# A fused decoder kernel: the barrier between loop bodies taken out, two semaphore sets in turn, and a new order of the steps

## The chip, the cores and the metric

One core of a Trainium2 chip runs the whole program. The metric is device time in microseconds for one launch, lower is better. The kernel before takes 6212.32 us (median of three runs, 6191.55 to 6227.75). The engines are PE (TensorE, matrix products), DVE (VectorE), ACT (ScalarE), POOL (GpSimd) and SP (SyncE, which here issues all DMAs).

## What is computed

Thirty-two sequences of 256 tokens by 256 features go through two decoder layers, each sequence on its own. Layer 0 is causal attention with 16 heads of 32, a cross step in the mLSTM form (gates, running sum and running maximum along the tokens, a decay matrix, weighted values, a normalisation per head), and a routed feed-forward of 16 columns of 64 neurons. Layer 1 is a Mamba step (a scan along the tokens), cross attention with 16 heads of 16, and a small attention over the tokens that a gate picks. Every step adds its input and normalises.

```python
x   = layernorm(x + attention(x))            # attn0_*
x   = layernorm(x + mlstm(x, ctx))           # mlstm_*
y   = layernorm(x + proj(onehot * gelu(x @ W_cols)) * p) ; x = layernorm(x + y)   # ffn0_*
# Mamba: 512 channels, 16 states
h_t = exp(dt_t * A) * h_(t-1) + dt_t * B_t * x_t ;  y_t = sum_n h_t * C_t         # mamba_*
x   = layernorm(x + out_proj((y + D * xc) * silu(z)))
x   = layernorm(x + cross_attention(x, ctx, mask))                                # xattn_*
x   = layernorm(x + g * attention(top half of the tokens by gate g))              # moe_*
```

## The kernel before

The work of one sequence is cut into three stages: FIRST (attention, mLSTM, feed-forward), SECOND (the front of Mamba and scan units 0 to 7) and THIRD (units 8 to 15, the rest of Mamba, cross attention, the gated attention). A loop body works on three sequences at once: FIRST of sequence b, the parts of SECOND and THIRD of b-1 and b-2. There are 34 bodies: two shorter ones that fill the pipeline, 30 full ones in a loop, two shorter ones that empty it.

A stage is a list of named steps, and the table ORDER gives one order for all of them. Every engine walks through the same list and issues its own share of each step, so the order on an engine is fixed by hand and an engine that waits holds back everything behind it. A step ends in semaphore increments and others wait on counts.

The names used later: `attn0_s`, `attn0_t`, `attn0_o` are scores, transposed weights and weighted values of attention, `attn0_out` and `attn0_ln` its projection and normalisation; `mlstm_p` and `mlstm_o` are the products of the mLSTM step; `xattn_*` is cross attention; `moe_gate`, `moe_rank`, `moe_pick`, `moe_qkv` choose the tokens and project them; `ffn0_c` are the column products with their Gelu, `ffn0_m` the one-hot masks. A scan unit is four steps: `mamba_m` (DVE product, line 1338), `mamba_u` (ACT exponentials, line 1022, then the DVE scan, line 1345), `mamba_c` (DVE product, line 1351) and `mamba_s` (PE sum, line 652). `mamba_y` takes four summed units.

PSUM is a ring of seven banks, filled in the order of the steps; class Ring works out which release a fill must wait for. The counts of all semaphores begin at zero in each body. That is what the barrier is for: at the end of a body every engine drains and increments `arrived`; SP waits for the four of them and for its DMAs, clears the whole range of semaphores (line 399) and increments `go`, on which all engines wait before the next body. Lines 1639 and 1669 of SP issue the next x and the output.

The lines at the seam, for the DVE:

```python
with nc.Fori(2, NB, engines=(dve.engine,), hint_back_edge=True) as b:
    run(ORDER)
    dve.drain().then_inc(arrived, 1)
    dve.wait_ge(go, b + 2)
```

## Time and profile before

| | |
|---|---|
| runs of the kernel | 6191.55, 6212.32, 6227.75 us |
| the profiled execution | 6190.16 us, span of its instructions 6188.4 us |
| busy in the span | PE 82%, DVE 77%, ACT 64%, POOL 4% |
| mean granted clock of PE | 0.898 of full |
| seams between bodies | 33, a clear at each |

The span is the time from the first to the last instruction; 1.8 us lie around it. An engine's busy time says how much it has to do, not what it waited for. Within a body the engines differ in load from stretch to stretch, so stretches are looked at apart. DMA moves 51 GB/s on average and its 16 engines are busy 18.5% of the span.

### The profile page before, as it was taken

The page shows a single profiled execution, that of the slowest core. Times are in us where ns is not written, and L with a number is a line of the kernel's source. Part 1 is how long each engine was busy: PE and PEld are TensorE (multiplying, and loading weights), DVE is VectorE, ACT ScalarE, POOL GpSimd, SP SyncE. Part 2 cuts the span into 40 slices and gives each one's busy share as a digit, 9 for nine tenths or more (in the row PEclk, how much of TensorE's full clock was granted, in tenths as well). Part 3 has the DMA queues.
Part 4 walks back from the last instruction along what each step waited for, and adds up shares of the span by engine and source line. Part 5 has one row for each costly group of instructions (what it writes and reads, how often), then busy time and mean ns, then how long its engine had stood idle before and what let it go on. Part 6 is the DMA issues. An engine that isn't in the chain of part 4 may idle for free.

```text
span 6188.4 us, 107237 instructions
## 1 busy us (share of the span) xinstructions
PE 5103.1 (82%) x40130; PEld 3560.3 (58%) x40130; DVE 4734.8 (77%) x7338; ACT 3976.0 (64%) x9347; POOL 248.2 (4%) x239
## 2 busy tenths in 40 slices
PE   5788888888888988888988888988888888888864
PEld 4455655666655655555655555655555665555642
DVE  2578787778787778787778787778787778787765
ACT  3466666666666767666767666767666767666743
POOL 0000000000000000000000000000000000000000
PEclk8799899989888999999999999999998989988977
DMA  2121212211212121112121112121112121112110
GB/s 67 52 59 42 62 35 62 59 52 42 61 36 62 52 59 42 54 43 62 52 59 42 54 43 62 52 59 42 54 44 62 52 58 43 52 45 62 52 44 12
DMA packets 150365, 317.19 MB, mean 51 GB/s; under 512 B 31008, under 2 KB 98744, under 8 KB 141648
## 3 DMA queue, kind: packets, MB, share of 16 engines
q1 hardware_dynamic: 149968, 310.84, 18.5%
q8 instruction: 379, 6.21, 0.4%
q14 instruction: 18, 0.15, 0.0%
HBM read 267.69 MB, written 42.99 MB: 50 GB/s over the span
## 4 chain that ended last, share of the span: by engine, by line
PE 51%; DVE 18%; DMA 10%; issue 9%; ACT 9%; SPq 1%; DVEq 0%; POOL 0%; ACTq 0%; another core or an unknown queue 0%
DMA x<-in_x 10%; PE bank L423 10%; PE bank L432 6%; PE bank L687 4%; DVE second L1345 3%; PE bank L697 3%; DVE second L1338 3%; PE bank L493 2%; PE bank L682 2%; DVE second L1351 2%; PE bank L563 2%; PE bank L538 2%; PE bank L713 2%; PE bank L511 2%; PE ybank L652 2%
## 5 line engine op out<-in xcount | busy, mean ns | idle before, releaser
L1345 DVE TENSOR_TENSOR_SCAN second<-second 128x1024 f32<-128x1024 f32 x512 | 1182.4, 2340 | 31.8 <-ACT second L1022 31.3
L1022 ACT ACTIVATE second<-second,anew 128x255 f32<-128x255 f32 x2048 | 848.9, 500 | 89.7 <-SPq L399 63.1
L1338 DVE TENSOR_TENSOR second<-second 128x1024 f32<-128x1024 f32 x512 | 632.0, 1269 | 89.3 <-PE ybank L652 60.5
L1351 DVE TENSOR_TENSOR second<-second 128x1024 f32<-128x1024 f32 x512 | 611.6, 1216 | 0.2
L1051 ACT ACTIVATE third<-bank,xnm 128x256 f32<-128x256 f32 x1024 | 397.8, 478 | 241.4 <-DVE xnm L1392 238.2
L652 PE MATMUL ybank<-second,sumi 128*32 128x256 f32 x4096 | 336.7, 406 | 239.8 <-DVE second L1351 239.4
L1392 DVE TENSOR_REDUCE xnm<-bank 128x4 f32<-128x1024 f32 x256 | 310.0, 1221 | 152.6 <-PE bank L687 148.7
L886 ACT ACTIVATE first<-bank,nmx 128x256 f32<-128x256 f32 x512 | 252.4, 493 | 167.4 <-DVE nmx L1182 163.3
L652 PEld LDWEIGHTS ybank<-second,sumi 128*32 128x32 f32 x4096 | 97.1, 110 | 380.8 <-DVE second L1351 332.6
L1060 ACT ACTIVATE third<-bank 128x1024 f32<-128x1024 f32 x256 | 259.8, 1028 | 60.9 <-PE bank L697 57.6
L687 PE MATMUL bank<-third 32*128 32x256 f32 x2048 | 293.5, 404 | 0.0
L432 PE MATMUL bank<-first 128*128 128x256 f32 x1024 | 248.8, 405 | 52.2 <-DVE first L1285 52.2
L414 PE MATMUL bank<-ident,x 128*128 128x128 f32 x640 | 115.1, 310 | 207.9 <-issue 107.2
L925 ACT ACTIVATE first<-bank,acol 128x256 f32<-128x256 f32 x256 | 121.3, 474 | 254.8 <-PE bank L538 253.8
L697 PE MATMUL bank<-ident,third 128*128 128x128 f32 x2048 | 274.1, 280 | 9.3 <-ACT third L1051 7.5
L423 PE MATMUL bank<-xT,first 128*128 128x256 f32 x1024 | 274.4, 428 | 0.0
L836 ACT ACTIVATE lnF<-agF,epsc 128x2 f32<-128x2 f32 x128 | 37.6, 293 | 360.1 <-DVE agF L1154 360.1
L697 PEld LDWEIGHTS bank<-ident,third 128*128 128x128 f32 x2048 | 225.0, 142 | 76.2 <-issue 51.0
L432 PEld LDWEIGHTS bank<-first 128*128 128x128 f32 x1024 | 205.4, 203 | 97.9 <-DVE first L1285 67.3
L687 PEld LDWEIGHTS bank<-third 32*128 32x128 f32 x2048 | 176.8, 186 | 123.6 <-issue 110.6
L423 PE MATMUL bank<-second,win 128*128 128x256 f32 x1024 | 241.6, 389 | 2.0 <-ACT second L847 2.0
L463 PE MATMUL bank<-first 32*128 32x256 f32 (+1 forms) x2048 | 235.9, 347 | 0.0
(293 smaller groups left out, 11690.7 us busy)
## 6 DMA issues: line engine op xcount, KB each, us to landing
second<-dt_rows SPq DMA_DIRECT2D x512, 128.0 KB, 3.2
second<-dx_rows SPq DMA_DIRECT2D x512, 128.0 KB, 3.6
first<-in_wproj SPq DMA_DIRECT2D x32, 1024.0 KB, 4.8
first<-in_wcols SPq DMA_DIRECT2D x32, 1024.0 KB, 5.4
second<-bc_rows SPq DMA_DIRECT2D x256, 128.0 KB, 2.9
dt_rows<-second SPq DMA_DIRECT2D x128, 128.0 KB, 2.4
dx_rows<-second SPq DMA_DIRECT2D x128, 128.0 KB, 2.4
x<-in_x SPq DMA_DIRECT2D x33, 256.0 KB, 2.8
```

The source lines that it names most:

```text
L423: last = mm(bk[:, m * n:(m + 1) * n], w[:, k, (m0 + m) * P:(m0 + m + 1) * P], src[:, k, 0:n], start=(k == 0), stop=(k == kt - 1))
L432: last = mm(bk[:, t * D:(t + 1) * D], src[:, k, t * P:(t + 1) * P], w[:, k, :], start=(k == 0), stop=(k == kt - 1))
L652: last = mm(ybank[32 * g:32 * g + 32, 0:T], sumi[:, :], hs[k % 2][:, g, :], start=(ng == 0), stop=(ng == NP - 1))
L687: last = mm(bk[:, m * T:(m + 1) * T], xqm[o:o + 32, m, j, qt * P:(qt + 1) * P], xkT[o:o + 32, j, :], start=False, stop=(m == 1), skip_grou ...
L697: last = pe.transpose(bk[:, m * P:(m + 1) * P], xpr[:, u % 2, m * T + k * P:m * T + (k + 1) * P], ident[:, :])
L1022: last = A(dA[k % 2][:, g, 1:T], dtR[ct % 2][:, g, 1:T], ACT.Exp, scale=anew[:, 4 * ct + g, ng:ng + 1])
L1051: last = A(xpr[:, u % 2, (m0 + m) * T:(m0 + m + 1) * T], bk[:, m * T:(m + 1) * T], ACT.Exp, bias=xnm[:, u % 2, m0 + m:m0 + m + 1])
L1060: A(xpT[:, g % 2, :, :, qt * P:(qt + 1) * P], pair.rearrange("p k (m q) -> p k m q", m=4), ACT.Copy).then_inc(ring.free(f"xTA{u}"), 1)
L1338: TTn(hs[k % 2], dxR[ct % 2], brep[:, ng, :].unsqueeze(1).to_broadcast([P, 4, T]), ALU.mult).then_inc(sig("dBx_ready"), 1)
L1345: dve.tensor_tensor_scan(flat, dA[k % 2].rearrange("p g t -> p (g t)"), flat, 0.0, ALU.mult, ALU.add).then_inc(sig("scanned"), 1)
L1351: TTn(hs[k % 2], hs[k % 2], crep[:, u % NP, :].unsqueeze(1).to_broadcast([P, 4, T]), ALU.mult).then_inc(sig("hc_ready"), 1)
L1392: dve.tensor_reduce(xnm[:, u % 2, :], pair.rearrange("p b (m k) -> p (b m) k", m=2), AX.X, ALU.max, negate=True).then_inc(sig("xattn_max"), 1)
```

## The change

Three things change together.

1. Every semaphore of a body exists twice, as two phases. A body uses one set and names the other `was`. Readers of buffers that the preceding body still uses now wait on counts of that set, where before the barrier covered it: for instance PE's first transposes wait for `x0_ready` of the other set, a fill of a bank waits for the last release of the bank in the preceding body, POOL's write of yB waits until the output is stored.
2. In the middle of a body stands a step `turn`: each of four engines drains and increments `passed`; SP waits for them and for the DMAs of the preceding body, clears the other set and opens the gate of the next body. An engine that ends its body waits for that gate, drains and goes on. The two phases make the loop two bodies long: 14 iterations of two bodies instead of 30 of one, and six bodies written out around them. To fit, several signals share one semaphore and are told apart by count.
3. ORDER is a new table. SECOND still ends with unit 7.

Of the diff, the core:

```diff
+        class Phase:
+            def __init__(self, k):
+                self.full = [sem(f"bank_full{i}_{k}") for i in range(NBANK)]
+                self.free = [sem(f"bank_free{i}_{k}") for i in range(NBANK)]
+                self.chain = {n: sem(f"{n}_done_{k}") for n in ("dve", "act", "pool")}
+                self.signals = {n: sem(f"{n}_{k}") for n in SIGNALS}
+                self.other_gate = sem(f"gate_{1 - k}")
+        phases = [Phase(0), Phase(1)]
...
             def open(self, pe, name):
                 i, _, before, _ = self.at[name]
                 if before:
-                    pe.wait_ge(bank_free[before[0]], before[1])
+                    pe.wait_ge(self.phase.free[before[0]], before[1])
+                elif self.past and self.past.last[i]:
+                    before = self.past.last[i]
+                    pe.wait_ge(self.past.phase.free[before[0]], before[1])
...
-                def run(steps):
-                    ring = Ring(steps)
+                def run(steps, before, k):
+                    sig, was = phases[k], phases[1 - k]
+                    past = Ring(before, was)
+                    ring = Ring(steps, sig, past)
+                    pe.wait_ge(gate(k), 1)
+                    pe.drain()
...
-                        if s == "attn0_x":
+                        if s == "turn":
+                            pe.drain().then_inc(sig("passed"), 1)
+                        elif s == "attn0_x":
+                            if "ffn0_m0" in before:
+                                pe.wait_ge(was("x0_ready"), 16)
...
-                with nc.Fori(2, NB, engines=(pe.engine,), hint_back_edge=True) as b:
-                    run(ORDER)
-                    pe.drain().then_inc(arrived, 1)
-                    pe.wait_ge(go, b + 2)
+                with nc.Fori(3, NB - 1, 2, engines=(pe.engine,), hint_back_edge=True):
+                    run(ORDER, ORDER, 1)
+                    run(ORDER, ORDER, 0)
...
                         elif s == "xattn_x":
                             pool.wait_ge(sig("x4_ready"), 2)
+                            if "moe_ln" in before:
+                                pool.wait_ge(was("stored"), 16)
...
+                        if s == "turn":
+                            if "ffn0_m0" in before:
+                                sp.wait_ge(was("x0_ready"), 16)
+                            if "moe_ln" in before:
+                                sp.wait_ge(was("stored"), 16)
+                            sp.wait_ge(sig("passed"), 4)
+                            sp.sem_clear(was.all)
+                            sp.sem_inc(gate(1 - k), 1)
...
 ORDER = """
-    mamba_m8 mamba_m9 mamba_u8 mamba_u9 mamba_c8 mamba_c9 attn0_x attn0_q mamba_m10 mamba_s8 mamba_s9 mamba_m11
+    attn0_x mamba_m8 mamba_u8 attn0_q mamba_c8 mamba_m9 mamba_u9 attn0_k attn0_s0 attn0_s1 attn0_s2 mamba_s8
```

What the new table does, on the two engines that carry most of the work. Line numbers differ, since the file grew: PE's 432, 652 and 723 are 464, 691 and 762 afterwards, DVE's 1162, 1338, 1345 and 1351 are 1207, 1387, 1394 and 1400.

PE in the loop of before, from the scores of cross attention on (682 and 687 are `xattn_s`, 697 is `xattn_t`, 432 with `wo` is `attn0_out`, 414 the transpose of x1):

```order
L682 MATMUL bank<-xmask,identb 128x512 x2
L687 MATMUL bank<-third 128x256 x4
L682 MATMUL bank<-xmask,identb 128x512 x2
L687 MATMUL bank<-third 128x256 x4
L432 MATMUL bank<-wo,first 128x256 x8
L697 MATMUL bank<-ident,third 128x128 x16
L682 MATMUL bank<-xmask,identb 128x512 x2
L687 MATMUL bank<-third 128x256 x4
L682 MATMUL bank<-xmask,identb 128x512 x2
L687 MATMUL bank<-third 128x256 x4
L414 MATMUL bank<-ident,x 128x128 x4
```

PE in the loop of the changed kernel, around the same projection (691 is `mamba_s`, 464 with `wo` is `attn0_out`, 455 with `win` is `mamba_xi` and `mamba_z`, 446 the transpose of x1 at the second place, 464 with `wout` is `mamba_out`):

```order
L691 MATMUL ybank<-second,sumi 32x256 x4
L446 MATMUL bank<-ident,x 128x128 x4
L464 MATMUL bank<-wo,first 128x256 x8
L455 MATMUL bank<-second,win 128x256 x8
L691 MATMUL ybank<-second,sumi 32x256 x8
L455 MATMUL bank<-second,win 128x256 x8
L446 MATMUL bank<-ident,x 128x128 x4
L464 MATMUL bank<-wout,second 128x256 x8
L547 MATMUL bank<-xT,gwc 8x256 x2
```

`attn0_out` and the transpose of x1 now stand before Mamba's output projection, and with them the rest of attention; before, they stood among the scores of cross attention.

PE in the loop of before, from the output projection of cross attention (432 with `xwo`) to the rank of the gate (723); 532, 538 and 547 are `mlstm_p`, 525 is `mlstm_ebc`:

```order
L432 MATMUL bank<-xwo,third 128x256 x4
L532 MATMUL bank<-trik,identb 128x384 x2
L538 MATMUL bank<-nmr,rows 128x256 x2
L538 MATMUL bank<-nmr,rows 128x128 x2
L547 MATMUL bank<-xT,first 128x256 x2
L547 MATMUL bank<-xT,first 128x128 x2
L525 MATMUL bank<-nmr,rows 128x256 x2
L532 MATMUL bank<-trik,identb 128x384 x2
L538 MATMUL bank<-nmr,rows 128x256 x2
L538 MATMUL bank<-nmr,rows 128x128 x2
L547 MATMUL bank<-xT,first 128x256 x2
L547 MATMUL bank<-xT,first 128x128 x2
L723 MATMUL bank<-ident,third 128x128 x2
L532 MATMUL bank<-trik,identb 128x384 x2
```

PE in the loop of the changed kernel over the same stretch (464 with `xwo`, 762 the rank, 640 `ffn0_gate`, 455 with `first` the columns, 769 and 774 `moe_pick`, 455 with `fwq` and `fwk` and 783 `moe_qkv`, 797 `moe_s`):

```order
L464 MATMUL bank<-xwo,third 128x256 x4
L691 MATMUL ybank<-second,sumi 32x256 x4
L640 MATMUL bank<-w,first 128x16 x2
L762 MATMUL bank<-ident,third 128x128 x2
L455 MATMUL bank<-xT,first 128x256 x8
L769 MATMUL bank<-third,x 128x128 x4
L774 MATMUL bank<-ident,third 128x128 x2
L455 MATMUL bank<-xT,first 128x256 x8
L455 MATMUL bank<-third,fwq 128x128 x4
L455 MATMUL bank<-third,fwk 128x128 x4
L783 MATMUL bank<-fwv,third 128x256 x2
L797 MATMUL bank<-third 128x128 x8
```

The mLSTM products have gone ahead, and between `xattn_out` and the rank only one scan sum and the gate product are left; the columns of the feed-forward now stand between the steps of the gated attention.

DVE in the loop of before, over the end of a body (1302 to 1154 are `ffn0_ln`, 1162 `ffn0_res`, 1338 and 1345 the next body's units 8 and 9):

```order
L1302 SCALAR_TENSOR_TENSOR x<-first,agF,lngr 128x256 x2
L1306 SCALAR_TENSOR_TENSOR first<-x,rsF,first 128x256 x2
L1151 BN_STATS stF<-first 128x6 x2
L1154 BN_AGGR agF<-stF 128x2 x2
L1360 SCALAR_TENSOR_TENSOR second<-second,dp,ybank 128x256
L1363 TENSOR_TENSOR second<-second 128x256
L1162 TENSOR_SCALAR x<-first,agF,rsF 128x256 x2
L1491 REGISTER_ALU
L1488 REGISTER_ALU
L1488 COMPARE_AND_BRANCH
L1338 TENSOR_TENSOR second<-second 128x1024 x2
L1345 SCALAR_TENSOR_TENSOR second<-second 128x1024 x2
```

DVE in the changed kernel, over the end of the first body in the loop (1505 to 1199 are `moe_y`, the two 1207 are `ffn0_res` and `moe_ln`, 1409 and 1412 `mamba_y1`, 1387 to 1400 the next body's unit 8):

```order
L1505 SCALAR_TENSOR_TENSOR yB<-bank,gg,x 128x256 x2
L1196 BN_STATS stB<-yB 128x6 x2
L1199 BN_AGGR agB<-stB 128x2 x2
L1207 TENSOR_SCALAR x<-first,agF,rsF 128x256 x2
L1207 TENSOR_SCALAR yB<-yB,agB,rsB 128x256 x2
L1409 SCALAR_TENSOR_TENSOR second<-second,dp,ybank 128x256
L1412 TENSOR_TENSOR second<-second 128x256
L1387 TENSOR_TENSOR second<-second 128x1024
L1394 SCALAR_TENSOR_TENSOR second<-second 128x1024
L1400 TENSOR_TENSOR second<-second 128x1024
```

The last steps of the gated attention have moved to the end of the body, and unit 8 of the next body follows without a branch or a barrier at this seam; at the other seam of the loop a branch remains.

## Rows read from the trace of the kernel before

**Rows 1.** The page's first part: busy time and share of the span by engine.

```profile
PE 5103.1 (82%) x40130; PEld 3560.3 (58%) x40130; DVE 4734.8 (77%) x7338; ACT 3976.0 (64%) x9347; POOL 248.2 (4%) x239
```

**Rows 2.** Line 399, the clear at each seam, first and last around the 30 loop bodies.

```profile
L399 SPq EVENT_SEMAPHORE_RANGE_CLEAR  x1: 169/169/169, 317.6 to 317.6; - x1
...
L399 SPq EVENT_SEMAPHORE_RANGE_CLEAR  x1: 169/169/169, 5891.6 to 5891.6; - x1
```

**Rows 3.** Busy time by stretch: length, PE, PEld, DVE, ACT, POOL, granted clock, DMA, GB/s.

```profile
2918.60:3106.60 188.00, 161.86 (x1254) 113.14 (x1254) 147.78 (x229) 124.33 (x292) 7.32 (x6) 0.89 0.19 51
3106.60:3291.00 184.40, 156.26 (x1254) 109.29 (x1254) 147.67 (x229) 123.95 (x292) 7.31 (x6) 0.92 0.20 52
3106.60:3164.00 57.40, 49.22 (x381) 34.31 (x382) 52.07 (x61) 40.15 (x94) 0.11 (x1) 0.92 0.03 11
3164.00:3247.00 83.00, 77.49 (x646) 52.77 (x646) 56.72 (x97) 56.09 (x134) 1.84 (x2) 0.92 0.33 89
3247.00:3291.00 44.00, 29.55 (x236) 22.22 (x228) 38.89 (x73) 27.71 (x66) 5.37 (x3) 0.91 0.15 37
```

**Rows 4.** Instructions in order of time over the seam at 3291.0, idle before in brackets.

```profile
3286.68 0.98 PE L652 MATMUL ybank<-second,sumi 128*32 128x256 f32 x8 [2.33 <-DVE second L1351]
3290.14 0.73 DVE L1162 TENSOR_SCALAR x<-first,agF,rsF 128x256 f32<-128x256 f32 x2
3291.60 3.29 ACT L1022 ACTIVATE second<-second,anew 128x255 f32<-128x255 f32 x8 [1.64 <-SPq L399]
3291.68 2.36 DVE L1338 TENSOR_TENSOR second<-second 128x1024 f32<-128x1024 f32 x2 [0.81 <-SPq L399]
3294.91 1.08 PE L414 MATMUL bank<-ident,x 128*128 128x128 f32 x4 [7.25 <-issue]
3296.68 5.58 PE L423 MATMUL bank<-xT,wq 128*128 128x256 f32 x16 [0.69 <-ACT xT L847]
3303.19 3.72 PE L423 MATMUL bank<-xT,wk 128*128 128x256 f32 x16
```

**Rows 5.** Waits of DVE from 3106.6 to 3164 (total, times, longest).

```profile
DVE second L1338 <- PE ybank L652: 2.5, 1, 2.5
```

**Rows 6.** Waits of DVE and PE from 3164 to 3355.

```profile
DVE yB L1162 <- ACT rsB L837: 2.4, 1, 2.4
PE bank L604 <- ACT first L959: 2.3, 1, 2.3
PE bank L525 <- ACT nmr L915: 2.3, 1, 2.3
```

**Rows 7.** Groups of instructions by line in the body 3106.6 to 3291, PE.

```profile
L432 PE MATMUL bank<-wo,first 128*128 128x256 f32 x16 | 3.7, 386 | 0.0
L423 PE MATMUL bank<-third,fwq 128*128 128x128 f32 x8 | 1.2, 288 | 0.0
L730 PE MATMUL bank<-third,x 128*128 128x128 f32 x8 | 1.2, 288 | 0.0
L423 PE MATMUL bank<-third,fwk 128*128 128x128 f32 x8 | 1.1, 275 | 0.0
L744 PE MATMUL bank<-fwv,third 128*128 128x256 f32 x4 | 1.0, 380 | 0.0
L723 PE MATMUL bank<-ident,third 128*128 128x128 f32 x2 | 0.7, 448 | 0.0
L758 PE MATMUL bank<-third 32*128 32x128 f32 x32 | 2.2, 296 | 0.1
L423 PE MATMUL bank<-xT,w 128*128 128x256 f32 x4 | 1.0, 379 | 0.0
```

**Rows 8.** The chain that ended last, in the same body: one output step of attention.

```profile
3162.49 1.44 PE bank L493 x32
```

**Rows 9.** Instructions at the seams at 164.5 and at 6054.3.

```profile
164.78 1.11 PE L414 MATMUL bank<-ident,x 128*128 128x128 f32 x4 [7.20 <-SPq L399]
...
6054.52 2.36 DVE L1338 TENSOR_TENSOR second<-second 128x1024 f32<-128x1024 f32 x2 [2.55 <-SPq L399]
```

More of the change, by code:

```diff
@@ L136, in part @@
 def part(*stages):
[L138 removed]
+    return [s for s in ORDER if s == "turn" or any(s in st for st in stages)]
 def build(nc, a, out):
@@ L1058, in run @@
                                 ring.made(act, "xO0")
+                            elif u == 0 and "moe_y" in before:
+                                past.made(act, "y5")
                             pair = ring.both(act, f"xTA{u}", f"xTB{u}")
```

436 lines of the change are left out of this document (221 added, 215 removed).

## The prediction

> **What bounds the kernel now.** The page's first part comes first: PE is busy 82% of the span and DVE 77% [rows 1]. Two engines that close to full leave little for a faster instruction; what can be won is idle time of both, and the question is where it lies. The clears give the rhythm: 30 loop bodies between 317.6 and 5891.6, so 5574 us or 185.8 us each [rows 2]. Busy time by stretch then shows that a body has three parts [rows 3]. In the 57.4 us after a seam DVE is the fuller engine (52.1 us, PE 49.2). In the next 83 us PE is (77.5, DVE 56.7). In the last 44 us it is DVE again (38.9, PE 29.6). The sum of the fuller engine is 168.5 of 184.4 us, so 16 us of a body are waits that neither engine covers, and the remaining loss is imbalance: PE idles 22.6 us in the first and last part, DVE 26.3 us in the middle.
>
> The seam itself, in order of time [rows 4]: PE ends at 3287.7, DVE at 3290.9, ACT and DVE begin again at 3291.6 and 3291.7, 0.81 us after DVE stopped. PE begins at 3294.9, and its 16 q matmuls take 5.58 us where the 16 k matmuls, eight us later, take 3.72. So the barrier costs DVE 0.8 us and PE far more, since PE's last work hangs on DVE and its first work on nothing of the preceding body except x.
>
> **The change part by part.** I work on one body, with the other gains and costs after it.
>
> Work moved between the stretches, the largest term. Attention's projection moves from the middle into the first part (3.7 us, [rows 7]), with two of the four output steps (1.44 us each, [rows 8]), two sets of transposes and the transpose of x1, for which I take 2 us as an estimate from the 1.44 of an output step. That is 8.6 us of PE. The gated attention from the rank to its scores moves from the middle into the last part: 0.7 + 1.2 + 1.2 + 1.1 + 1.0 + 2.2 = 7.4 us, and the two transposes of `permT` and one `moe_t` for about 1 more, 8.4 together [rows 7]. Back into the middle come the hidden product (1.0 us), the similarities and the transpose before them, `mlstm_hn` and one scan sum, some 3.6 us. PE's middle part loses 8.6 + 8.4 - 3.6 = 13.4 us. The first part grows to 49.2 + 8.6 = 57.8 us of PE beside 52.1 us of DVE plus about 4 for the moved normalisation and copies, so its fuller engine rises from 52.1 to 57.8. The last part gets 34.4 us of PE beside 38.9 of DVE, from which about as much DVE work goes (units 4 and 5 in part) as comes (the gate's chain): no change. Net: -13.4 + 5.7 = -7.7 us.
>
> The seam. DVE's 0.81 us goes [rows 4]. DVE also waits 2.5 us in the first part for a scan sum that stands on PE behind the q matmuls [rows 5]; it will find another place, I count nothing. PE's late start goes beside DVE's tail: the last DVE steps (`moe_y`, `ffn0_res`, `moe_ln`, `mamba_y1`) need no PE, and the transposes, q and k of the next body need no DVE. The q matmuls then run at the k matmuls' pace if PE has not stood long: 5.58 - 3.72 = 1.9 us of PE work less in a part that PE now bounds. Granted clock over that first stretch is 0.92, a mean of the levels 2.4 and 1.2 GHz. The TensorE: Matmul & The Clock Gate page of the Trainium skill (section "HAM oscillation — how this bites in real kernels") says that a gap which comes back in every turn of a loop makes each turn start cold, and the same page (Part 1, "What's actually happening") would have one write the start of a kernel off as below 1% of the span; by the first rule the gain is this 1.9 us in every body, by the second about nothing. The two q and k rows agree with the first. Seam in all: -0.8 - 1.9 = -2.7.
>
> What is added. Two drains on each engine in place of one, and the gate. The gate is opened when all engines have passed `turn`, which stands after `mlstm_hn`, two thirds down the body, so nobody waits for it; SP is free there, since its next step is the reload after unit 3. The nearest row for a stop and start is DVE's whole barrier, 0.81 us [rows 4]: a drain alone costs between 0 and 0.8, I take 0.25 each, 0.5. The waits on the other set are met long before, except two on SP: cF waits for the last statistics and the reload behind `mamba_y1` now stands behind the output's store. Both are read some 25 us later (units 12, `mlstm_c`). Behind PE's wait for x stands only the next body. Cost 0; without that cover at most the 2.55 us that DVE waits at the last seam, where a landing DMA is the last to arrive [rows 9].
>
> New waits. With 57.8 and 56 us in one part both engines are full together, and chains that were hidden come out. The clearest is on PE: `xattn_out`, then one scan sum and the gate product, then the rank, which needs DVE's statistics, ACT's two steps, normalisation, product with the gate weights, an exponential and a copy. Before, two sets of mLSTM products and `mlstm_ebc` stood there and hid it. The columns stand behind the rank now, so PE idles about 5 us, and in the part where DVE is the fuller engine. It costs the body only what DVE waits itself. Its like today: 2.4 us for ACT at the normalisation, and PE's two longest, 2.3 and 2.3 [rows 6]. Bounds for the sum of new waits: below, -3, as waits go that the 16 us contain; above, 16, as many again. I take +1.9, near one such wait.
>
> Per body: -7.7 - 2.7 + 0.5 + 1.9 = -8.0 us, so 177.8.
>
> Three seams lie outside the 30. At 164.5 PE stood 7.2 us and at 6054.3 DVE 2.55 [rows 9], and both can go, since in the first the serial end of `ffn0_*` can run beside the next x. The third is one like the others, 2.7: 12 us together. What the new table does to the four short bodies, which are bound by their chains, I put at 0, between -15 and +15.
>
> Sum: 6190.2 - 30 x 8.0 - 12 = 5938 us, against the profiled execution, which lies 0.36% below the median shown. I forecast 5940.
>
> **The rivals.** I call a difference under 0.5% (31 us) no change, about what a measurement of this kernel can tell.
>
> *The order moves work but wins no time; only the barrier counts.* For it: the three parts overlap less sharply than my table by stretch, and the old order was as dense in its middle (77.5 of 83). Against: DVE idles 26.3 us there. Then a body gains 2.7 - 0.5 = 2.2 us: 6190 - 66 - 12 = 6112.
>
> *No new waits and the old ones shrink.* The two full engines overlap like the middle part today, at 93%. Without the +1.9 and with -3 instead a body is 12.9 us shorter: 6190 - 387 - 12 = 5791. Against: the chains through ACT have two engines to hold up.
>
> *The clock.* Two bodies of the same code take 184.4 and 188.0 us at a granted clock of 0.92 and 0.89, with 156.3 and 161.9 us of PE [rows 3]. If the 5 us hole before the rank costs the higher clock once in each body, it gives back 3.6 of the 8.0: 6190 - 132 - 12 = 6046.
>
> *Slower: the chain before the rank and the one-hot.* The place is the last part. PE meets the rank, then the pick, then the one-hot masks, each behind a DVE-ACT-DVE or DVE-POOL chain, and the scan products between them wait for ACT, where the Gelu steps and the exponentials stand in line. If DVE waits there too, PE and DVE take turns rather than overlap. It decides once these waits exceed 12.3 us in a body (8.0 plus the 1.9 counted and the 2.4 of today); with 15 a body is 2.7 us longer: 6190 + 81 - 12 = 6259. For it: three such chains instead of one. Against: the columns stand between rank and pick and DVE has scans to run.
>
> *It doesn't do what it says.* If the gate opened late, the seams would look as before: SP's `turn` would have to wait, and it has 60 us of slack. I give it nothing of its own.
>
> **How the numbers follow.** Forecast 0.50, barrier only 0.20, fully dense 0.12, clock 0.08, slower 0.10. The range is 5840 to 6160: it holds the forecast with the lower part of its bounds, the clock case, nearly all of the barrier case and part of the dense one, and leaves out about 0.2. Faster: 0.50 + 0.12 + 0.08 + 0.16 of the 0.20 = 0.86. Same: 0.04 of the barrier case and 0.02 of the slow one, 0.06. Slower: 0.08.
>
> **What would show it.** Right: `passed` clears half way down a body with nobody waiting on SP at the seam; PE's first transposes directly behind `moe_y`, and q at the pace of k; bodies of 176 to 180 us; the first part with PE near 57 us and the middle under 72; the transposes before the rank with some 5 us idle ahead of them. Wrong: bodies above 182 with DVE waits of 3 us and more for ACT or PE in the last part (the slower rival), a middle part that still takes 80 us (barrier only), or a mean clock under 0.88 (the clock). It is also wrong if the short bodies at both ends change by more than 15 us.

## The result: 5.2% slower, and the profile after

The changed kernel takes 6529.37 us (median of 6527.32, 6529.37 and 6542.12), the ratio to before is 1.052, with an interval from 1.047 to 1.057. The prediction was 5940, faster; its direction is wrong. The page of the kernel after, first its span, then busy time and share by engine, then the granted clock of PE in 40 equal slices:

```profile
span 6540.4 us, 107322 instructions
...
PE 5419.6 (83%) x40130; PEld 3712.4 (57%) x40130; DVE 4781.8 (73%) x7338; ACT 3991.6 (61%) x9345; POOL 337.3 (5%) x239
...
PEclk7788898888888888988888888888988888888977
```

Against [rows 1] DVE does hardly more, while PE is busy 316 us longer with the same 40130 matmuls: 10 us for each of the 32 sequences. The mean granted clock fell from 0.898 to 0.86. The clears stand half way down the body now (two of them: first and last start):

```profile
L1674 SPq EVENT_SEMAPHORE_RANGE_CLEAR  x2: 139/142/144, 3226.2 to 3424.4; - x2
```

A body is 198.2 us here; the 26 from the fifth clear of this line on have a mean of 198.0, where [rows 2] give 185.8. The first two and the last intervals of the loop are shorter (194.8, 194.0 and 191.7), so the whole is better counted from PE's first q matmul of the first full body to that of the last, 29 bodies: 5391.0 us before and 5732.1 after, 185.9 and 197.7 a body. The rest of the launch is 797.4 and 808.3 us. With the thirtieth body taken off it is 611.5 and 610.6, so outside the full bodies next to nothing was won.

Busy time by stretch (length, PE, PEld, DVE, ACT, POOL, granted clock, DMA, GB/s). The cuts lie where the prediction's list of moved work puts them: the first part runs from PE's first transpose of the new x to the end of Mamba's output projection, the middle from there to the end of the gate product `L640`, then comes PE's hole before the rank, and the last part begins with the rank:

```profile
3287.25:3350.05 62.80, 54.62 (x441) 39.00 (x442) 56.88 (x75) 43.03 (x104) 0.11 (x1) 0.97 0.11 30
3350.05:3438.02 87.97, 79.93 (x550) 49.23 (x550) 58.33 (x79) 57.02 (x128) 8.32 (x4) 0.81 0.33 88
3438.02:3445.34 7.32, 0.00 (x0) 0.00 (x1) 6.75 (x18) 4.52 (x9) 0.00 (x0) 0.67 0.00 1
3445.34:3485.20 39.86, 35.19 (x264) 27.86 (x264) 27.18 (x60) 19.98 (x54) 1.89 (x1) 0.85 0.00 1
```

Beside [rows 3] the first part is 5 us longer, with the work that was moved into it, at a better clock. The middle, out of which work was moved, is 5 us longer too, at a clock of 0.81 in place of 0.92. The last part is 4 us shorter, but a hole of 7 stands ahead of it. (At the seams the cuts of before lie at the clear and those of after at PE's transposes, so the first and the last part compare roughly.)

Groups by line of the kernel after (busy us and mean ns of one, then idle time before them and what ended it), the scores of cross attention, the rank and the one-hot on PE, and on DVE the maxima of the scores and the copy of the gated attention's q:

```profile
L726 PE MATMUL bank<-third 32*128 32x256 f32 x2048 | 454.5, 583 | 0.0
L762 PE MATMUL bank<-ident,third 128*128 128x128 f32 x64 | 22.0, 448 | 255.0 <-DVE third L1465 255.0
L652 PE MATMUL bank<-identb,first 128*128 128x128 bf16 x512 | 65.3, 289 | 106.7 <-POOL first L1563 106.7
L1442 DVE TENSOR_REDUCE xnm<-bank 128x4 f32<-128x1024 f32 x256 | 312.9, 1223 | 402.1 <-PE bank L726 398.1 <-ACT third L1098 0.5
L1483 DVE TENSOR_SCALAR third<-bank,hmask 128x128 f32<-128x128 f32 x64 | 19.5, 346 | 240.1 <-PE bank L455 240.1
```

The same groups of the kernel before:

```profile
L687 PE MATMUL bank<-third 32*128 32x256 f32 x2048 | 293.5, 404 | 0.0
L723 PE MATMUL bank<-ident,third 128*128 128x128 f32 x64 | 22.0, 447 | 11.7 <-DVE third L1415 11.7
L616 PE MATMUL bank<-identb,first 128*128 128x128 bf16 x512 | 34.1, 220 | 0.5 <-POOL first L1515 0.5
L1392 DVE TENSOR_REDUCE xnm<-bank 128x4 f32<-128x1024 f32 x256 | 310.0, 1221 | 152.6 <-PE bank L687 148.7 <-issue 4.0
L1433 DVE TENSOR_SCALAR third<-bank,hmask 128x128 f32<-128x128 f32 x64 | 19.2, 342 | 7.7 <-PE bank L423 7.7
```

Two waits of DVE grew, by 7.8 and 7.3 us a body: for score products that take 583 in place of 404 ns each, and for q, which stands on PE behind the columns. Two of PE grew, by 7.6 us before the rank and 3.3 before the one-hot (idle time over 32, after less before).

The rank and what stands around it in order of time: PE, then DVE's wait for q, with ScalarE's table loads ahead of the rank:

```profile
3238.15 0.62 PE L640 MATMUL bank<-w,first 128*128 128x16 f32 x4 [0.46 <-ACT first L1000]
3247.10 0.69 PE L762 MATMUL bank<-ident,third 128*128 128x128 f32 x2 [8.34 <-DVE third L1465]
3247.59 6.22 PE L455 MATMUL bank<-xT,first 128*128 128x256 f32 x16
...
3254.75 3.62 PE L455 MATMUL bank<-xT,first 128*128 128x256 f32 x16
...
3258.85 0.61 DVE L1483 TENSOR_SCALAR third<-bank,hmask 128x128 f32<-128x128 f32 x2 [7.83 <-PE bank L455]
...
3236.33 1.28 ACT L1000 ACT_TABLE_LOAD   x1
...
3238.11 1.28 ACT L1065 ACT_TABLE_LOAD   x1
...
3241.13 1.28 ACT L871 ACT_TABLE_LOAD   x1
...
3242.74 1.28 ACT L872 ACT_TABLE_LOAD   x1
```

PE stands 8.3 us for DVE, then works off two column steps in 6.2 us that later take 3.6, and DVE stands 7.8 us for it. They take turns.

### The profile page after: what moved, and what is told of

Same layout as the page of the kernel before. It is cut to its first block and busy times, and to the rows that moved or that the text cites. A ratio compares the mean times of both kernels' runs of the same rounds, so it can differ in the third digit from the quotient of the medians.

```text
span 6540.4 us, 107322 instructions
## 1 busy us (share of the span) xinstructions
PE 5419.6 (83%) x40130; PEld 3712.4 (57%) x40130; DVE 4781.8 (73%) x7338; ACT 3991.6 (61%) x9345; POOL 337.3 (5%) x239
## 5 line engine op out<-in xcount | busy, mean ns | idle before, releaser
L1387 DVE TENSOR_TENSOR second<-second 128x1024 f32<-128x1024 f32 x512 | 613.8, 1219 | 87.2 <-PE ybank L691 64.9
L1400 DVE TENSOR_TENSOR second<-second 128x1024 f32<-128x1024 f32 x512 | 610.4, 1213 | 2.4
L726 PE MATMUL bank<-third 32*128 32x256 f32 x2048 | 454.5, 583 | 0.0
L736 PE MATMUL bank<-ident,third 128*128 128x128 f32 x2048 | 346.3, 315 | 46.0 <-ACT third L1098 23.0
L726 PEld LDWEIGHTS bank<-third 32*128 32x128 f32 x2048 | 262.1, 277 | 212.8 <-issue 178.2
L736 PEld LDWEIGHTS bank<-ident,third 128*128 128x128 f32 x2048 | 258.8, 159 | 164.6 <-issue 94.7
L455 PE MATMUL bank<-xT,first 128*128 128x256 f32 x1024 | 310.5, 472 | 0.0
L455 PEld LDWEIGHTS bank<-xT,first 128*128 128x128 f32 x1024 | 248.5, 249 | 46.6
L1228 DVE TENSOR_REDUCE nmx<-bank 128x2 f32<-128x512 f32 x256 | 176.7, 690 | 129.6 <-PE bank L499 129.6
L455 PE MATMUL bank<-xT,wq 128*128 128x256 f32 x512 | 173.7, 512 | 85.9 <-ACT xT L882 85.9
L762 PE MATMUL bank<-ident,third 128*128 128x128 f32 x64 | 22.0, 448 | 255.0 <-DVE third L1465 255.0
L464 PE MATMUL bank<-first 128*128 128x256 f32 x1024 | 231.3, 385 | 1.6 <-DVE first L1332 1.4
```

What stands on the lines that cost most here:

```text
L455: last = mm(bk[:, m * n:(m + 1) * n], w[:, k, (m0 + m) * P:(m0 + m + 1) * P], src[:, k, 0:n], start=(k == 0), stop=(k == kt - 1))
L726: last = mm(bk[:, m * T:(m + 1) * T], xqm[o:o + 32, m, j, qt * P:(qt + 1) * P], xkT[o:o + 32, j, :], start=False, stop=(m == 1), skip_grou ...
L736: last = pe.transpose(bk[:, m * P:(m + 1) * P], xpr[:, u % 2, m * T + k * P:m * T + (k + 1) * P], ident[:, :])
L1387: TTn(hs[k % 2], dxR[ct % 2], brep[:, ng, :].unsqueeze(1).to_broadcast([P, 4, T]), ALU.mult).then_inc(sig("dBx_ready"), 1)
L1400: TTn(hs[k % 2], hs[k % 2], crep[:, u % NP, :].unsqueeze(1).to_broadcast([P, 4, T]), ALU.mult).then_inc(sig("hc_ready"), 1)
```

## Experiments

All ratios below are to the kernel before, run beside it on the same chip. Its medians there were 6200 to 6213 us, so 13 us between two experiments say nothing. Body lengths are means over the loop from the clears.

### Which part costs: the barrier or the order

e1 is the changed kernel with the old table, `turn` put behind `mlstm_hn`. e2 is the kernel before with the new table.

```diff
 # e1, in the changed kernel
-    attn0_x mamba_m8 mamba_u8 attn0_q ...   (the new ORDER)
+    mamba_m8 mamba_m9 mamba_u8 mamba_u9 ... mlstm_hn turn moe_t2 ...   (the old ORDER)
 # e2, in the kernel before
-    mamba_m8 mamba_m9 mamba_u8 mamba_u9 ...
+    attn0_x mamba_m8 mamba_u8 attn0_q ...   (the new ORDER without turn)
```

> The changed kernel (two sets of semaphores, no barrier) with the old order, `turn` put behind `mlstm_hn`. It computes the whole reference. Theory A, the new order is what costs: removing the barrier alone gives the 2.2 us a body and the 12 us at the other seams that the prediction worked out, so 6212 - 66 - 12 = 6134 us, between 6100 and 6180. Theory B, the missing barrier costs (drains, gates, waits on the other set, PE's clock behind a seam without a rest): a good part of the 12 us a body that the profile shows as lost comes here too, 6212 to 6530, and above 6240 in any case.

> The kernel before, with its barrier, and the new order without `turn`. Theory A: the order costs the whole loss and what the barrier's removal gave back, 30 x (12.1 + 2.2) = 430 us, so about 6640, in any case above 6500. Theory B: the order is harmless, 6180 to 6250, or even gives the 5.3 us a body that the prediction had from moved work and new waits (6050).

e1: 6091.16 us, ratio 0.980 (0.978 to 0.983), body 182.6. e2: 6896.17 us, ratio 1.111 (1.108 to 1.114), body 207.8. So taking the barrier out gives 3.2 us a body on the old order and 9.8 on the new one, and the new order costs 15.4 without the barrier and 22.0 with it. The whole loss is the order. PE's busy time tells the two apart again (page of e1):

```profile
PE 5056.9 (83%) x40130; PEld 3521.8 (58%) x40130; DVE 4736.2 (78%) x7338; ACT 3978.3 (65%) x9347; POOL 247.2 (4%) x239
```

Per body PE works 156.2 us in e1 and 168.4 in the changed kernel (312.3 and 336.8 over two bodies each) at clocks of 0.93 and 0.87, and idles 26.4 and 29.6. Of 15.4 us 12.2 are the same matmuls done more slowly. This is an account of where the time is spent; what the clock costs is tested further down.

### Filling or shortening the hole before the rank

```diff
 # e3
-    ... mamba_c4 ffn0_in mamba_m5 xattn_out mamba_s3 mamba_u5 xattn_ln ffn0_gate moe_gate moe_rank ffn0_c0 ...
+    ... mamba_c4 mamba_m5 xattn_out mamba_s3 mamba_u5 xattn_ln moe_gate moe_rank ffn0_in ffn0_gate ffn0_c0 ...
 # e4
+    ... xattn_ln moe_gate ffn0_in ffn0_gate ffn0_c0 ffn0_c1 moe_rank moe_pick ffn0_c2 ...
 # e9
-    ... moe_pick ffn0_c2 ffn0_c3 moe_qkv ffn0_top ...
+    ... moe_pick moe_qkv ffn0_c2 ffn0_c3 ffn0_top ...
```

> The changed kernel with `ffn0_in` and `ffn0_gate` moved behind `moe_rank`. In the profile ScalarE loads a table four times (1.28 us each) between the hidden Gelu and the gate's exponential, on the chain for which PE stands 8.3 us before the rank; here the Gelu stands beside the columns' Gelu and three of the four loads should vanish altogether. Theory A (the hole is on the path): PE's wait before the rank falls from 8 to 3 us or less, the body loses 4 to 5 us, 6529 - 30 x 4.5 = 6395, between 6360 and 6440. Theory C, as the prediction said of this hole (DVE is the fuller engine there, PE's idle time costs nothing): 6529 within 20 us.

> As the run with the tables behind the rank, but `ffn0_in`, `ffn0_gate` and the first two column steps stand between `moe_gate` and `moe_rank`, so PE has 8 us of work of its own while the gate's chain runs. Theory A: no hole before the rank, the clock does not fall to 1.2 GHz there, body 6 to 8 us shorter than in the changed kernel, 6529 - 30 x 7 = 6320, between 6280 and 6380. Theory C: 6529 within 20 us. A third way: the gated attention's own chain starts later by the columns and becomes the end of the body, then it is slower than the run with the tables behind the rank.

> The changed kernel with `moe_qkv` moved ahead of the last two column steps, directly behind `moe_pick`. In the changed kernel VectorE stands 7.5 us a body before it copies the gated attention's q (for the projection, which stands on TensorE behind the pick and eight column matmul groups), against nothing of the kind before. Theory T (in the last part TensorE and VectorE take turns: one stands for the rank, then the other for q): VectorE's wait falls by the 3.6 us of two column steps, and the body by 2 to 4: 6529 - 30 x 3 = 6440, between 6410 and 6480. Theory E (the gated attention's chain to the seam has slack; the loss is elsewhere): 6529 within 20 us.

e3: 6566.32 (ratio 1.057, 1.054 to 1.060). e4: 6682.37 (1.076, 1.073 to 1.078). e9: 6532.39 (1.054, 1.052 to 1.056), no change against 6529. My expectations of a gain missed in all three. e3 did lose four table loads a body, and yet PE still waits 249 us in all before the rank, since the work that stood ahead of it had gone too, and DVE's wait for q rose from 240 to 326. In e4 the waits moved on along the chain: 204 us of PE before the gate product `L640`, 196 of DVE for the rank's copy. In e9 DVE's wait for q fell from 240 to 146, and a new one of 180 us, for the exponential of `ffn0_top`, took its place. In this part each engine meets the other's chain whichever comes first.

### Which stretch of the new order

Each table is the first steps of one order up to a cut and then all that is left in the other's order. e5 is the old one with only x and q in front.

```diff
 # e5, old order
-    mamba_m8 mamba_m9 mamba_u8 mamba_u9 mamba_c8 mamba_c9 attn0_x attn0_q mamba_m10 ...
+    attn0_x mamba_m8 attn0_q mamba_m9 mamba_u8 mamba_u9 mamba_c8 mamba_c9 mamba_m10 ...
 # e6: new up to mamba_z, then old
 # e7: old up to xattn_ln, then new
 # e10: new up to xattn_o1, then old
```

> No barrier and the old order, but `attn0_x` and `attn0_q` at the front of the body, ahead of `mamba_m8` and behind it. In the run with the barrier alone removed PE still stands 5.8 us at the seam for ScalarE's copy of x, and its 16 q matmuls take 5.56 us. If those two are on the path a body loses 2 to 5 us: 6091 - 30 x 3 = 6000, between 5940 and 6040. If DVE, which is busy without a break there, sets the pace of the first part: 6091 within 20 us.

> No barrier; the new order from the seam to `mamba_z`, everything behind it in the old order. It asks where the 15.4 us a body lie by which the new order is worse than the old (198.0 against 182.6). Theory M (the loss lies in the middle and last parts: the products of mLSTM and cross attention with few rows at 1.2 GHz, and the late gated attention): the new first part is free or a gain, 6091 within 40 us, or down to 6000. Theory F (moving attention's projection ahead of its seam overloads the first part, against the first term of the prediction): half of the 15.4 us or more comes here, 6091 + 30 x 8 = 6330.

> No barrier; the old order up to `xattn_ln`, everything behind it in the new order, so the gated attention runs beside the feed-forward part and ends the body. Theory G (the loss is this late gated attention, a serial chain over three engines that has nothing behind it): 6091 + 30 x 10 = 6390, between 6300 and 6550. Theory K (the loss is the middle, where PE runs 27 us of a body at 1.2 GHz among products of 8 and 32 rows): 6091 + 30 x 3 = 6180, between 6090 and 6240.

> No barrier; the new order from the seam up to `xattn_o1`, and the old order behind it, so the gated attention runs by itself before the feed-forward part and mLSTM has already been worked off beside cross attention. It parts the 15.4 us a body. The new first part alone costs 8.3 of them, the new last part alone, on the old middle, costs 22.3. Theory L (the late gated attention is what costs): this kernel is better than the changed one, 6091 + 30 x 8.3 = 6340 or less. Theory P (whichever of mLSTM and the gated attention runs without the other exposes its chain, so the old order was better by keeping these two together): the gated attention's chain now lies bare, TensorE stands before the rank, the pick and q one after another, and the kernel is slower than the changed one, 6600 to 6800.

| | us | ratio (interval) | body |
|---|---|---|---|
| e5, x and q first | 6343.34 | 1.022 (1.019 to 1.025) | 191.2 |
| e6, first part new | 6359.56 | 1.025 (1.021 to 1.028) | 191.2 |
| e7, last part new | 6775.94 | 1.091 (1.088 to 1.095) | 204.8 |
| e10, first and middle new | 6766.74 | 1.092 (1.090 to 1.094) | 205.2 |

Against e1's 182.6 the new first part costs 8.6 by itself and the new last part 22.2; all three together cost 15.4. So the parts are not independent: the new last part on the old middle leaves mLSTM's chain bare (the wait of DVE on `L599` is 221 us where e1 has 34), and the new middle before the old last part leaves the gated attention's chain bare (PE waits 170 us before the rank, 105 before the pick). Theory P is what happened. Theory F fits e6, G fits e7 in direction but gave 6390 for 6776, and e5 fits neither of its two ways.

e5 has a cause of its own, the place on ScalarE. ACT and DVE over the seam of e5:

```profile
3190.32 0.60 ACT L911 ACTIVATE first<-bank 128x512 f32<-128x512 f32 x1 [3.92 <-PE bank L455]
...
3192.48 2.88 ACT L1065 ACTIVATE second<-second,anew 128x255 f32<-128x255 f32 x7
...
3194.20 2.29 DVE L1394 TENSOR_TENSOR_SCAN second<-second 128x1024 f32<-128x1024 f32 x1 [5.44 <-ACT second L1065]
```

With q ahead of `mamba_u8` ScalarE waits for q's matmuls before it makes the exponentials that the scan needs, and DVE stands 5.4 us. In e1 the same place reads:

```profile
3061.12 2.36 DVE L1387 TENSOR_TENSOR second<-second 128x1024 f32<-128x1024 f32 x2 [0.16 <-issue]
...
3064.36 5.56 PE L455 MATMUL bank<-xT,wq 128*128 128x256 f32 x16 [5.81 <-ACT xT L882]
```

There PE stands 5.8 us, and DVE, which has no gap, sets the pace.

### Fewer table loads on the good order

```diff
 # e11: e1 and one hint
                         elif s == "ffn0_top":
                             ring.taken(act, "gate")
+                            act.preload_act_table_set(LOG_EXP)
 # e12: e1 with the columns together
-    ... ffn0_gate mamba_c4 ffn0_top moe_ln ffn0_c1 ffn0_c2 ffn0_c3 ...
+    ... ffn0_gate mamba_c4 ffn0_c1 ffn0_c2 ffn0_c3 ffn0_top moe_ln ...
```

> No barrier, the old order, and one hint to ScalarE: ahead of the two exponentials of `ffn0_top` the table that holds both logarithm and exponential is loaded, in place of an automatic one for the exponential there and one each for the logarithm and the exponential of `moe_ln` behind it. It takes away 2 of 8 loads a body, 2.57 us. VectorE waits 2.3 us a body for just those (`moe_ln`). If this is on the path: 6091 - 30 x 2.3 = 6022, between 6010 and 6050. If what follows waits for something else by then: 6091 within 15.

> No barrier, the old order, with `ffn0_top` and `moe_ln` moved behind the four column steps, so that all Gelu steps stand together and four of the eight table loads a body go, 5.1 us of ScalarE. The one-hot, which GpSimd widens for 3.5 us and TensorE waits for, comes later by the columns' 5 us. If the loads are what bounds the stretch: 6091 - 30 x 3 = 6000, between 5970 and 6040. If the one-hot's chain is: TensorE stands before the masks, 6091 + 30 x 2 = 6150, up to 6200.

e11: 6137.38 (0.990, 0.988 to 0.991), 46 us slower than e1, where I expected 69 faster. e12: 6312.23 (1.019, 1.017 to 1.020); PE now waits 190 us for the one-hot and DVE 207 for an exponential, so the second of its two ways came, larger than bounded. In e11 the two loads are gone and so is DVE's wait, but the instruction behind it, the normalisation of yB, grew (groups by line, e1 and then e11):

```profile
L1207 DVE TENSOR_SCALAR yB<-yB,agB,rsB 128x256 f32<-128x256 f32 x64 | 23.5, 410 | 73.2 <-ACT rsB L872 73.2
```

```profile
L1208 DVE TENSOR_SCALAR yB<-yB,agB,rsB 128x256 f32<-128x256 f32 x64 | 64.2, 1043 | 1.7 <-ACT rsB L872 0.6
```

In order of time in e11, it runs beside GpSimd's widening of the one-hot and ends just behind it:

```profile
3062.12 2.09 DVE L1208 TENSOR_SCALAR yB<-yB,agB,rsB 128x256 f32<-128x256 f32 x2
...
3061.85 1.89 POOL L1564 COPY first<-ohb 128x2048 bf16<-128x2048 bf16 x1 [11.04 <-DVE ohb L1323]
```

So the wait of before had covered GpSimd's copy: 1.3 us of the 2.3 come back at once, and PE's v products rose from 120 to 155 us, as the clock now falls once more in the first part.

### The clock, cause or companion

In the changed kernel, 3 us stretches of the middle part (columns as above):

```profile
3370.00:3373.00 3.00, 1.82 (x6) 0.78 (x6) 0.96 (x1) 1.70 (x5) 0.00 (x0) 0.89 0.57 158
3373.00:3376.00 3.00, 3.00 (x11) 1.31 (x10) 0.62 (x1) 0.00 (x0) 0.00 (x0) 0.50 0.88 227
...
3385.00:3388.00 3.00, 3.00 (x18) 2.00 (x18) 1.22 (x1) 0.72 (x2) 0.00 (x0) 0.50 0.08 30
...
3403.00:3406.00 3.00, 3.00 (x12) 1.34 (x12) 1.42 (x2) 0.77 (x3) 0.00 (x0) 0.50 0.71 298
```

PE never idles there, but works at 1.2 GHz for 17 and again for 10 us, the first time behind mLSTM's short products and a hole of 1.5 us, the second behind a hole of 2.0. The first test only adds work. The others add products that nobody waits for inside a hole, so that no other engine sees a change:

```diff
 # e8, in mlstm_p three times, in xattn_s twice, the mask product that opens each bank
+                                for _ in range(3):
                                     mm(bk[:, 0:384], identb[:, :], trik[...], start=True, stop=False, ...)
 # e13 to e18
+                    def warm(name, n):
+                        bk = ring.open(pe, name)
+                        for _ in range(n):
+                            mm(bk[:, :], identb[:, :], xmask[:, 0, :]..., start=True, stop=True, ...)
 # e13, the changed kernel: before the rank
+                            warm("grow", 28)
                             pe.wait_ge(sig("gate_dve"), 4)
 # e14, old order: before the cross attention's output and mlstm_ebc
+                            warm("y4", 5)
                             ring.taken(pe, "xO1")
...
+                            warm("ebc", 9)
                             pe.wait_ge(sig("er_ready"), 1)
 # e15, old order: warm("q0", 14) before q;  e16: e14 and e15
 # e17, the changed kernel: warm("ebc", 7), warm("mO1", 9) before mlstm_o1
 # e18: e17, warm("grow", 28) and warm("m0", 13) before the one-hot masks
```

> The changed kernel with PE work added and nothing else changed: the mask product of 128 rows that opens each bank is made three times ahead of mLSTM's products and twice ahead of cross attention's scores. The result is the same. At 2.4 GHz that is 16 x 0.16 + 16 x 0.21 = 6 us a body more. Theory K (products of few rows let the granted clock fall, and the fall costs the time): the clock stays at 2.4 GHz for longer between `mlstm_p0` and `xattn_s3`, the 8-matmul groups of the scores take 1.1 in place of 2.1 us, and the body gains up to 13 - 6 = 7 us, 6529 - 200 = 6330; at least it does not grow by 6. Theory W (the clock is not moved by what rows are used): the groups stay at 2.1 us, and the extra work costs 6 to 12 us a body, 6710 to 6890.

> The changed kernel; ahead of its wait for the gate TensorE makes 28 products that nobody reads (128x512, bf16, 0.21 us each at 2.4 GHz, 6 us together, in a hole of 8). Nothing else moves. Theory K (the fall of the clock in the hole is a cause): the two column steps behind the rank take 3.7 in place of 6.2 us, and as VectorE stands 7.5 us for what lies behind them, the body gets 2 to 3 us shorter: 6529 - 75 = 6455, between 6430 and 6490. Theory G (the clock only goes along; the length is set by the chains over three engines): 6529 within 15 us, or slower by what of the products juts out of the hole.

> No barrier, the old order; 5 such products ahead of the cross attention's output (a hole of 1.3 us) and 9 ahead of `mlstm_ebc` (a hole of 2.3). Behind these two holes TensorE runs some 19 us at 1.2 GHz through mLSTM's products and outputs. Theory K: the clock holds, TensorE's work there shrinks by up to 8 us a body, and it is the fuller engine there: 6091 - 30 x 5 = 5940, between 5880 and 6010. Theory G: the clock holds but VectorE and ScalarE set the pace, 6091 within 20. If the products with 8 and 32 rows let the clock fall in any case: 6091 to 6130.

> No barrier, the old order; 14 such products ahead of q at the seam, where TensorE stands 5.8 us for ScalarE's copy of x and the q matmuls take 5.6 us in place of 3.7. VectorE has no gap there. Theory K in the prediction's form (q's 1.9 us count in every body): 6091 - 55 = 6036, between 6020 and 6060. Theory V (VectorE sets the pace of the first part): 6091 within 15 us.

> The two sets of products together, on the old order without the barrier. If both act by themselves the gains add: theory K 5890, between 5830 and 5960; theory G with V 6091 within 25 us.

> The changed kernel with 7 idle products ahead of `mlstm_ebc` (a hole of 1.5 us) and 9 ahead of `mlstm_o1` (2.0 us), the two places behind which TensorE runs 17.5 and 9.5 us of the middle part at 1.2 GHz. Theory K (the clock is most of the loss): 27 us at 1.2 GHz are 13 us of work at 2.4, the scores' groups take 1.1 in place of 2.1 us, VectorE's wait for them falls from 12.4 to under 6 us a body, and the body loses 8 to 13: 6529 - 30 x 10 = 6230, between 6140 and 6290. Theory G (the new order's chains set the length, the clock fills slack): 6529 down to 6470.

> As the run before, with 28 products ahead of the rank and 13 ahead of the one-hot masks (a hole of 3.1 us) besides. Theory K: 2 us more for the rank and 2 more for the one-hot, 6230 - 30 x 4 = 6110, between 6020 and 6180, about level with the old order without the barrier (6091). If chains hold half of the loss: 6250 to 6350. In no case does it come to the 5940 of the old order with its clock held, if the new order's late gated attention costs anything by itself; if it does come there, the order as such was harmless.

| | order | us | ratio (interval) | body |
|---|---|---|---|---|
| e8 | new | 6590.91 | 1.061 (1.058 to 1.064) | 199.0 |
| e13 | new | 6461.56 | 1.038 (1.035 to 1.041) | 195.6 |
| e17 | new | 6245.82 | 1.006 (1.004 to 1.008) | 187.7 |
| e18 | new | 6116.14 | 0.986 (0.984 to 0.987) | 182.6 |
| e14 | old | 5939.95 | 0.955 (0.953 to 0.957) | 177.5 |
| e15 | old | 6113.73 | 0.983 (0.980 to 0.985) | 183.8 |
| e16 | old | 5951.30 | 0.957 (0.954 to 0.960) | 178.2 |

e8 decides nothing: the scores' products went from 583 to 515 ns, and PE's busy time rose by 51 us for 192 us of added work, but the work itself lies on the path and the span rose by 53. e13 gave 68 us where theory K said 75, but this is a net gain: the mean granted clock of the loop rose only from 0.870 to 0.879, since the clock now stands low for longer in the middle. e17 and e18 came within 20 us of what theory K said. e14 is the clearest. The same 24 us of mLSTM in e1 and in e14:

```profile
3166.00:3190.00 24.00, 20.34 (x162) 13.22 (x158) 17.04 (x40) 10.97 (x33) 0.00 (x0) 0.72 0.12 45
```

```profile
3266.00:3290.00 24.00, 22.03 (x220) 14.81 (x212) 19.58 (x46) 13.24 (x39) 0.00 (x0) 1.00 0.20 68
```

and where the added products stand in e14:

```profile
3269.35 1.25 PE L472 MATMUL bank<-xmask,identb 128*128 128x512 bf16 x5
3270.74 1.99 PE L464 MATMUL bank<-xwo,third 128*128 128x256 f32 x8
...
3273.87 2.12 PE L472 MATMUL bank<-xmask,identb 128*128 128x512 bf16 x9
3276.46 1.12 PE L569 MATMUL bank<-nmr,rows 8*128 8x256 f32 x4 [0.47 <-ACT nmr L965]
```

3.4 us of useless work a body keep 2.4 GHz through the part, and the body falls by 5.1 us. With 5939.95 us e14 is the fastest kernel of the study, 4.5% faster than before. (That this is the number of the forecast is chance: it has the old order.) e15 held the clock for q (its products, group by line, below, take 389 ns each against 512 in e1 and 548 before) and gained nothing, 6113.73 us against 6091.16. By itself it is no clean test, since the clock falls behind q instead and the v products take 707 ns in place of 610. e16 is the better one: q takes 385 ns and v 636, and the body is 178.2 us against 177.5 in e14. That fits DVE setting the pace there.

```profile
L455 PE MATMUL bank<-xT,wq 128*128 128x256 f32 x512 | 120.6, 389 | 55.6 <-ACT xT L891 55.6
```

On the new order e17 brings 284 us back. Its scores and maxima, to be read beside the two groups of the changed kernel above:

```profile
L736 PE MATMUL bank<-third 32*128 32x256 f32 x2048 | 290.4, 401 | 0.0
L1452 DVE TENSOR_REDUCE xnm<-bank 128x4 f32<-128x1024 f32 x256 | 309.8, 1220 | 149.1 <-PE bank L736 145.1 <-ACT third L1108 0.5
```

DVE's 7.8 us more before the maxima were the clock and nothing else. e18 comes to 6116, 413 us below the changed kernel. Its wait for q is 167 us in place of 240: that one is mostly the order.

## Why the prediction was wrong

Cutting 22 bodies each of the changed kernel, e17 and e18 at the same steps as above gives these mean lengths. The forecast is the prediction's own, for the moved work alone: 57.4 + 5.7, 83.0 - 13.4 and 44.0.

| | first | middle | hole | last | body |
|---|---|---|---|---|---|
| before [rows 3] | 57.4 | 83.0 | | 44.0 | 184.4 |
| forecast | 63.1 | 69.6 | | 44.0 | 176.7 |
| changed kernel | 62.7 | 87.0 | 8.2 | 40.1 | 198.0 |
| e17, clock held in the middle | 62.7 | 77.2 | 7.8 | 40.0 | 187.7 |
| e18, held nearly throughout | 62.8 | 75.9 | 8.3 | 35.6 | 182.6 |

- *Work moved, -7.7 us a body.* This is the step that failed, and in it the term of the middle part, -13.4: the part grew by 4.0 us, to 87.0 for a forecast of 69.6. Some 10 of these 17 us are the clock. In the changed kernel mLSTM's products stand beside cross attention, the clock falls twice, and e17, which fills the two holes, brings the middle down to 77.2. I had priced each matmul at the duration it had in its old neighbourhood. The other 7.6 us no experiment explains. A part of them is a list that was too long: of the four output steps of attention three already stand ahead of the cut at 3164 (the one of [rows 8] starts at 3162.49), so one moves and not two. The first part's term was about right, 62.7 for 63.1, though the seam's 2.7 us should have come off it; by itself this part of the new order costs 8.6 us (e6). The last part came out 4 us shorter than "no change"; the hole ahead of it is the term "new waits" below.
- *The seam, -2.7.* The size was about right, the sum wasn't. e1 gives 3.2 us a body, where the seam with the drains had 2.2, and 118 us in all; where its last us comes from is open. PE's transposes do stand directly behind `moe_y`:

```profile
3285.86 1.13 PE L835 MATMUL bank<-third 128*128 128x256 f32 x4
3287.25 0.63 PE L446 MATMUL bank<-ident,x 128*128 128x128 f32 x4 [0.26 <-issue]
3290.66 5.25 PE L455 MATMUL bank<-xT,wq 128*128 128x256 f32 x16 [2.78 <-ACT xT L882]
```

  But q takes 5.25 us, not 3.7: the hole only moved behind the transposes, as ScalarE copies x late. And e16 beside e14 shows that q at full pace is worth nothing in time. The 1.9 us were a wrong term; the Trainium skill's page TensorE: Matmul & The Clock Gate (section "HAM oscillation — how this bites in real kernels") says that a long wait that comes back in each turn of a loop makes every turn start cold. The traces agree with it: q's matmuls take 5.58 us before, 5.56 in e1 and 5.25 in the changed kernel. The mistake was to apply it to the one gap beside which PE is not what counts, and not to the holes in the middle.
- *What is added, +0.5, and waits on the other set, 0.* Nothing speaks against it: SP clears 61 us ahead of the seam, and no engine waits for the gate there. e1's 3.2 us contain it.
- *New waits, +1.9.* Mis-sized. The place was right (PE's hole before the rank, 8.0 us a body for the 5 I gave), and so was its release, but not that all but 1.9 of it is hidden: DVE then stands 7.5 us itself for q, and PE 3.3 for the one-hot. The four waits above grew by 26 us a body in all, beyond the upper bound of 16, though they overlap in time and 7.8 of them are the clock's, in the middle. Hole and last part together are 48.3 us, 4.3 more than before.
- *The other seams, -12, short bodies 0.* Together they gave 1 us (611.5 to 610.6) and 3 in e1. PE's first q of the first full body starts at 321.9 us before, 321.7 in e1 and 329.8 in the changed kernel: the first seam gave nothing, and the new order made the short bodies at the start 8 us longer. It hardly matters beside the rest.
- *The rivals.* Two were at work together. "The clock" had 0.08 and a price of 3.6 us for one fall a body, in the hole before the rank; filling that hole gives 2.4 net (e13), and filling the two that I didn't see 10.3 (e17). "The chain before the rank and the one-hot" had 0.10, and its picture, PE and DVE in turns, is what the steps around the rank show; its threshold of 12.3 us was passed only if the waits of both engines (8.0, 3.3 and 7.5) are added, though they overlap. "The order wins nothing; only the barrier counts" is e1's time without its order: 6112 forecast, 6091 measured.
- *The signs.* Clears half way down: yes. q at the pace of k: no. Bodies of 176 to 180: no, 198. First part near 57 us of PE: 54.7. Middle under 72: no, 87.0, which is the sign of the rival "only the barrier counts". A hole of 5 us before the rank: 8.3. Of the signs against, bodies above 182, waits of DVE over 3 us in the last part and a clock under 0.88 (0.86) are all there.

How the loss parts: the changed kernel lies 438 us above e1. Holding the clock on the new order gives 413 of them back (e18), but it gives 151 to the old order as well (e14). Measured with the clock held on both, the new order is 176 us slower, 5.1 us a body and the rest in the short ones. I put that down to its chains; what e18's 57 added products a body cost, against 14 in e14, was not measured. The rest of the 438, some 260 us, is that the new order loses the clock more often: by the mean granted clock over 20 bodies of the loop PE runs at 1.2 GHz for 51.5 us of a body in the changed kernel (0.870) and 27.3 in e1 (0.925). This division rests on the holes that were filled; e14 still runs at 1.2 GHz for 10.2 us of a body, at the seam, and e18 for 5.5. Left open is why a fall follows one hole and not another of the same length: in e1 PE stands 1.29 us ahead of a scan sum among attention's products and keeps 2.4 GHz, in e11 it stands 1.29 at the same step and loses it.

## What to carry over

Before moving work between stretches, read the granted clock in pieces of a few us and ask of each piece what it would be in the new place; a matmul's duration belongs to its surroundings. Where PE bounds a stretch and has small holes in it, products that nobody reads are a cheap first try: 3.4 us of them a body brought 151 us here, and taking the barrier out 118. A wait that looks removable may cover another engine's work, and two chains that hide each other should be moved together or not at all.

## What was new about the hardware

- Holes of only 1.3 and 2.35 us behind mLSTM's short products were followed by some 19 us mostly at 1.2 GHz (e1); filled, the same part runs at a clock of 1.00 (e14). The difference is 151 us of 6091.
- A logarithm followed by an exponential costs two table loads of 1.28 us, at `L871` and `L872`, when another table is in. The Trainium skill's page ScalarE: Activation LUTs (section "Table sets: the hidden batching unit") counts one load for this pair, as one set holds both. The trace disagrees unless that set is asked for by name, as e11 does; then both loads are gone.
- VectorE's normalisation of 128x256 in f32 takes 0.74 us for two and 2.09 beside a GpSimd copy of 1.89. The Trainium skill's page GPSIMD Engine Reference (section "1. Specifications") says that GpSimd's interfaces to SBUF are shared with VectorE, with contention for its instructions in a two-port mode or with two inputs from SBUF. The trace fits: the normalisation starts 0.27 us behind the copy and ends 0.47 behind it. Which mode it runs in is not shown. In the changed kernel GpSimd itself is busy 337 us against 248 with the same instructions.
